# Order of TensorE's work inside an attention slot, and of the rotary prologue

## What was changed

In a slot TensorE's order was: scores 0, row maxima, values, transposed scores, scores 1, half projection, transposes, scores 2. It becomes: scores 0, row maxima, transposed scores, scores 1, scores 2, values, half projection, transposes. In the prologue the first two rotary groups are taken through to their planes before the third begins, on VectorE, ScalarE and GpSimd alike. In the first layer the raw x of the next batch element is loaded in four parts, in four slots, each with its own semaphore.

```diff
@@ sync
-                if split_x and s % 32 == 10 and s // 32 + 1 < B:
-                    c = s // 32 + 1
+                c, k = s // 32 + 1, s % 32 - 10
+                if split_x and c < B and 0 <= k < KT:
                     sp.wait_ge(plane_l, GROUPS_QK * c)
-                    load_raw(c, work[:, :, :].rearrange("p a t -> p (a t)"))
+                    sp.dma_start(work[:, k, :], xt_in[0][c][:, k, :]).then_inc(raw_in[k], 16)
@@ gpsimd
-                if n >= 1:
+                if n < 2:
+                    rest(n)
+                elif n > 2:
                     rest(n - 1)
@@ scalar
-                if n == 3:
+                if n == 4:
                     weights_hi(2)
                 if n < GROUPS_QK:
                     plane_high(n)
-                if n >= 1:
+                if n < 2:
+                    plane_middle(n)
+                elif n > 2:
                     plane_middle(n - 1)
...
-                    act.wait_ge(xraw_in, 16 * (c + 1))
+                    act.wait_ge(raw_in[k], 16 * c)
@@ vector
-            for n in range(GROUPS_QK + 2):
-                if n == 3:
+            def rope(n):
+                src, c = qk_bank(n), rope_b(n)
+                dve.wait_ge(qk_done, n + 1)
...
+            rope(0)
+            rope(1)
+            plane_low(0)
+            plane_low(1)
+            for n in range(2, GROUPS_QK):
+                rope(n)
+                if n == 2:
                     dve.wait_ge(const_in, 32)
                     dve.tensor_copy(identb[:, :], ident[:, :]).then_inc(consts, 1)
                     dve.tensor_copy(flat(masks), at[:, :]).then_inc(consts, 1)
+                if n >= 4:
+                    plane_low(n - 2)
                 if n == 6:
                     weights_lo(2)
...
+            plane_low(6)
+            plane_low(7)
             weights_lo(3)
@@ tensor
                     max_rows((s - 5) // 4)
-                Q, part = divmod(s - 11, 4)
-                if 0 <= Q < NQUADS and part < 3:
-                    values(Q, part)
                 if 0 <= s - LAG < NH:
                     scores_t(s - LAG)
                 if s < NH:
                     scores(s, 1)
+                    scores(s, 2)
+                Q, part = divmod(s - 11, 4)
+                if 0 <= Q < NQUADS and part < 3:
+                    values(Q, part)
                 if s % 2:
                     second_half(s - 1)
                 else:
...
                     transposes(i)
-                if s < NH:
-                    scores(s, 2)
```

More of the change, by code:

```diff
@@ L279, in attention_phase @@
         trig_in, const_in, consts, ones_set = sem("trig_in"), sem("const_in"), sem("consts"), sem("ones_set")
-        xraw_in, x_hi_done, x_split, x_loaded = sem("xraw_in"), sem("x_hi_done"), sem("x_split"), sem("x_loaded")
+        xraw_in, raw_in, x_hi_done, x_split, x_loaded = sem("xraw_in"), [sem(f"raw_in{k}") for k in range(KT)], sem("x_hi_done"), sem("x_split"), sem("x_loaded")
         qk_done, v_done, o_done, tr_done = sem("qk_done"), sem("v_done"), sem("o_done"), sem("tr_done")
@@ L685, in _ @@
             dve.wait_ge(trig_in, 32)
-            for n in range(GROUPS_QK + 2):
-                if n == 3:
+            def rope(n):
+                src, c = qk_bank(n), rope_b(n)
+                dve.wait_ge(qk_done, n + 1)
+                if n >= 4:
+                    dve.wait_ge(rope_sum, n - 3)
+                if n >= 6:
+                    dve.wait_ge(plane_l, n - 5)
+                dve.tensor_tensor(rope_a(n), src, cosr[:, :], ALU.mult).then_inc(rope_read, 1)
+                dve.tensor_tensor(c[0:64, :], src[64:P, :], sinr[0:64, :], ALU.mult).then_inc(rope_read, 1)
+                dve.tensor_tensor(c[64:P, :], src[0:64, :], sinr[64:P, :], ALU.mult).then_inc(rope_read, 1)
+            rope(0)
[5 more added lines that the diff above has]
+                if n == 2:
                     dve.wait_ge(const_in, 32)
```

## The program it belongs to

```python
x = layernorm(x + attn(x, wq, wk, wv, wo))         # rotary, causal softmax
x = layernorm(x + gated_ffn(x, W1, W3, W2))        # 512 -> 1792 -> 512
x = layernorm(x + attn(x, wq1, wk1, wv1, wo1))     # rotary, causal softmax
x = layernorm(x + x @ dequantised_nf4(w_idx).T + bias)

def attn(x, wq, wk, wv, wo):
    q, k, v = rotary(x @ wq.T), rotary(x @ wk.T), x @ wv.T     # per head
    p = softmax(where(causal, q @ k.T * 16 ** -0.5, -inf))
    return (p @ v) @ wo.T
```

## Baseline

| | |
|---|---|
| time, median of 3 | 1876.82 us (1874.08 to 1877.86) |
| profiled execution, its own time | 1880.16 us |
| its span | 1878.6 us |
| TensorE busy | 1568.1 us, 83% |
| VectorE busy | 976.6 us, 52% |
| GpSimd busy | 888.6 us, 47% |
| ScalarE busy | 712.4 us, 38% |
| exp of one head on ScalarE (L598) | 256 times, 1237 ns each |
| row maximum over 512 columns (L709) | 552 or 688 ns in the mean, by group |

### Profiler output for the unedited kernel

The page is one execution under the profiler, slowest core; times in us unless marked ns, Lnnn a source line. Parts: engine busy times, 40 slices in busy tenths (PEclk is TensorE's granted clock), DMA queues, the critical chain, the costliest instruction groups (busy, mean ns, idle before and its releaser), DMA issues. The chain is left out here.

```text
span 1878.6 us, 26965 instructions
## 1 busy us (share of the span) xinstructions
PE 1568.1 (83%) x9634; PEld 1057.8 (56%) x9634; DVE 976.6 (52%) x1777; ACT 712.4 (38%) x1018; POOL 888.6 (47%) x1340
## 2 busy tenths in 40 slices
PE   5778999999988189999999996567899899998754
PEld 4445555555544168878788785444555555555443
DVE  6655566566563489421312313465656656657215
ACT  3346546556544155211211211223553544544200
POOL 5236446446322388577686876421442532521132
PEclk9889999999998589999999998779999999999877
DMA  5544545645543790220401301533233353353185
GB/s 192 146 97 126 146 103 155 167 116 158 149 128 99 230 362 8 96 79 7 145 6 56 95 11 62 193 107 101 82 100 105 114 154 84 113 129 109 35 285 180
DMA packets 165176, 226.80 MB, mean 121 GB/s; under 512 B 17601, under 2 KB 127553, under 8 KB 160193
## 3 DMA queue, kind: packets, MB, share of 16 engines
q1 hardware_dynamic: 153184, 188.81, 35.0%
q0 software_dynamic: 6304, 31.46, 4.8%
q10 hardware_dynamic: 5568, 4.98, 0.8%
HBM read 155.17 MB, written 69.25 MB: 119 GB/s over the span
## 5 line engine op out<-in xcount | busy, mean ns | idle before, releaser
L598 ACT ACTIVATE a_pt<-a_ps 128x1280 f32<-128x1280 f32 x256 | 316.6, 1237 | 250.5 <-PE a_ps L971 248.5
L709 DVE TENSOR_REDUCE a_fm<-a_ps 128x1 f32<-128x512 f32 (+1 forms) x512 | 270.7, 552 | 212.8 <-PE a_ps L928 212.5
L922 PE MATMUL a_ps<-a_ks,a_qs 96*128 96x512 bf16 (+3 forms) x1024 | 247.9, 310 | 33.3 <-DVE a_fm L709 16.2
L965 PE MATMUL a_ps<-a_qs,a_ks 99*128 99x512 bf16 (+3 forms) x1024 | 234.8, 308 | 31.3 <-ACT a_pt L598 22.3
L709 DVE TENSOR_REDUCE a_bm<-a_ps 128x4 f32<-128x512 f32 x256 | 176.0, 688 | 114.2 <-PE a_ps L928 114.2
L965 PEld LDWEIGHTS a_ps<-a_qs,a_ks 99*128 99x128 bf16 x1024 | 91.6, 99 | 207.8 <-issue 97.0
L74 PE MATMUL f_ps<-f_x_hi,f_w_hi 128*128 128x512 f32 x448 | 178.1, 398 | 31.7 <-DVE f_w_lo L1297 21.4
L993 PE MATMUL a_pv<-a_pt,a_vaug 128*17 128x512 f32 (+3 forms) x2048 | 181.3, 449 | 14.7 <-ACT a_pt L598 14.7
L1200 POOL TENSOR_SCALAR f_code<-f_idx 128x128 f32<-128x128 int32 x240 | 181.1, 755 | 17.4
L928 PE MATMUL a_ps<-a_masks,a_identb 128*128 128x128 bf16 (+1 forms) x768 | 184.6, 243 | 0.0
L75 PE MATMUL f_ps<-f_x_lo,f_w_hi 128*128 128x512 f32 x448 | 176.9, 395 | 0.0
(11 more groups left out here) (191 smaller groups left out, 3252.0 us busy)
## 6 DMA issues: line engine op xcount, KB each, us to landing
a_qs<-q_planes SPq DMA_DIRECT2D x64, 192.0 KB
a_ks<-k_planes SPq DMA_DIRECT2D x64, 192.0 KB
a_wpiece<-in_w SPq DMA_DIRECT2D x84, 128.0 KB, 2.5
a_wpiece<-in_mean_w SPq DMA_DIRECT2D x84, 128.0 KB, 4.4
f_w_diff<-in_w SPq DMA_DIRECT2D x21, 512.0 KB, 8.9
f_w_base<-in_mean_w SPq DMA_DIRECT2D x21, 512.0 KB, 8.9
q_planes<-a_pl SPq DMA_DIRECT2D x24, 384.0 KB, 2.5
k_planes<-a_pl SPq DMA_DIRECT2D x24, 384.0 KB, 3.9
```

Of the source, the lines that this page charges most:

```text
L598: act.activation(pt[:, G % PTR, :], ps[1][:, 0:SC], ACT.Exp, scale=float(D) ** -0.5).then_inc(exp_done, 1)
L709: dve.tensor_reduce(out, ps[0][:, c0:c0 + n * k].rearrange("p (a k) -> p a k", k=k), AX.X, ALU.max).then_inc(s_read, 1)
L922: return pe.matmul(ps[0][:, S_AT[i]:S_AT[i] + P * (i + 1)], qs[0:ROWS, q % RING, c0 + i * P:c0 + (i + 1) * P], ks[0:ROWS, q % RING, c0:c0 ...
L965: return pe.matmul(ps[1][:, ST_AT[j]:ST_AT[j] + T - P * j], ks[0:rows, q % RING, c0 + j * P:c0 + (j + 1) * P], qs[0:rows, q % RING, c0 + P ...
```

## Measured

Slower: a run takes 0.6% more time than it did.

The changed kernel takes 1886.38 us in the median of 5 runs (1883.33 to 1887.41), the kernel before 1874.5 us in 5 runs (1870.38 to 1877.86); the ratio is 1.006, 95% interval 1.0042 to 1.0078. 41 us less were forecast.

What follows compares the result with a forecast made beforehand. TensorE bounds the attention phases (busy 92.62 of 100 us) with its arithmetic unchanged, so only waits can be won: 22 + 25 - 6 = 41 us less, giving 1836 us, range 1808 to 1866.

Steps and rivals of the forecast that it cites:

- the price of moving the value products: Attention slots: transposed scores lose the value products' cover, 1.05 us in the slot waiting for the maxima's DMA; 6 us added.
- the waits on exp: TensorE's waits on exp, 22.3 and 14.7 us, left unchanged: as much work as before lies between two transposed scores.
- The row maxima: TensorE's row maxima wait on the slot before's maxima on VectorE, 27.2 us in 62 waits; 22 us taken as gone.
- The wait for the swap: Next projection group waits for ScalarE's copy out of the shared bank, 31.6 us in 48 waits; 25 us taken as gone.
- The maxima's DMA: Transposed scores' waits in the slot with the maxima's DMA, 7.7 us in all before; 6 us added for lost cover.
- The rotary prologue: Reordered prologue sends the first planes off sooner but starts later groups later; counted as zero.
- The named way to the other side: Maxima's DMA late in nearly all 64 quads, exp waits grow: 47 us lost again, about 1895 us; chance of slower 0.08.

## Looking back

### Why the prediction was wrong

It expected 1836 us and the kernel takes 1886.4, 0.6% more than before.

**The main cause** is the place of the value products behind the score units. With the new slot order alone the kernel takes 1884.7 us; with the same order, but the value products in front of the transposed scores, 1845.6 us. Those 39 us ate the 31 us that the filler (the half projection) at the end of the slot gains by itself (1876.8 to 1845.6 us). These are differences of medians; the ratios to the kernel before, 1.0045 and 0.9859, make them 35 and 26 us.

**The step that failed** was the price of moving the value products. The prediction put 6 us on it, for the DMA of the maxima, and left the waits on exp as they were, since "as much work as before lies between two transposed scores"; the move cost 39 us. The amount of work is the same, but the argument took exp to start whenever its transposed scores are done. ScalarE also waits for value products: exp writes six tiles in turn and waits for the one that the last third of a quad's products (those of four heads, made in three slots) still reads, and the copy of the value projection waits for the products that read the old values. With the products behind, both wait in the very slot: in the changed kernel exp waits 81.7 us in 55 times, where it waited for none, and the copy 15.5 us for 8.6. ScalarE works in order, so a held copy also holds the exp behind it. In a value projection slot of the changed kernel's timeline:

```profile
1386.37 1.05 PE L1005 MATMUL a_pv<-a_pt,a_vaug 128*17 128x512 f32 x8
...
1387.55 0.60 ACT L581 ACTIVATE a_vaug<-a_pj 128x512 f32<-128x512 f32 x1 [3.96 <-PE a_pv L1005]
...
1388.57 1.23 ACT L600 ACTIVATE a_pt<-a_ps 128x1280 f32<-128x1280 f32 x1
...
1389.85 0.39 PE L977 MATMUL a_ps<-a_qs,a_ks 99*128 99x512 bf16 x1 [2.04 <-ACT a_pt L600]
```

The Trainium skill, "PSUM — Partial Sum Buffer", section "Engine vs sequencer instructions", calls ScalarE's queue a strict FIFO; these rows agree: the copy ends 3.96 us of idleness, exp comes after it and another ScalarE operation, TensorE waits 2.04 us. TensorE's waits show it in three places: transposed scores on exp 22.3 to 43.9 us; scores on the copied maxima 0.5 to 12.6 us, a wait that the sum did not have (the last third and the half projection had stood between the maxima and them; with the projection alone moved it was 4.6); and transposes on the copy, none to 3.1 us.

**How far this account reaches.** That the held ScalarE adds to the wait on exp is shown in the second attention phase. With a seventh tile there exp waited for no value product any more, and the transposed scores waited 10.1 us for exp instead of 18.2; with the copy moved behind exp as well it was 4.0, less than the 7.3 of the kernel before. Most of the time did not come back with it: the phase went from 595.5 to 592.9 and 588.1 us, while products in front, with the old prologue, made it 568.3 instead of 592.4. So letting go of ScalarE gave back 7 of some 24 us there, partly because TensorE then waited 8.5 us instead of 1.6 for the later copy. How the rest of the 39 us arises stays open.

The waits do not add up to the 39 us either. Between the two slot orders, products behind and in front, the span differs by 40.3 us (1883.0 and 1842.7). Of these 20.7 us are idle time of TensorE, and 19.6 us are counted as busy (1581.3 and 1561.7) for the same 9634 matmuls. What the busy part is made of is not shown. The entry into a projection right behind value products (last section) and a granted clock of 0.927 instead of 0.933 over the execution may be in it.

**How the loss divides.** With the last third of the products back in front the slot order took 1856.1 us, with the first two thirds 1866.3 us: gains of 28.6 and 18.4 us, together more than the 39. From the first to the last matmul of the two attention phases of the profiled executions, one for each order, they are 25.8 and 13.7 us of 39.3. The first gain lies in the query and key slots, the second in the value projection slots. With the last third in front exp waited for no product, and yet the transposed scores waited 39.9 us for it (43.3 with all behind); with the first two in front exp was held 81.7 us, as with all behind, and yet they waited only 29.3 us. That was not expected. Products in front of the transposed scores also cover their wait, as the prediction said of the DMA; that this is the rest is a guess, and no run separates it.

**The terms of the sum.** The row maxima gained 23.6 us (27.2 to 3.6), forecast 22: right. The wait for the swap, ScalarE's copy of a projection out of the shared bank, gained 12.5 us (31.6 to 19.1), forecast 25: half. The maxima's DMA cost 3.8 us (7.7 to 11.5), forecast 6: near, but 2.6 of it is a single wait (5.4 to 8.0). The two waits on exp, counted as unchanged, went from 37.0 to 46.6 us together (the value products' own fell from 14.7 to 2.7). In all TensorE's idle time stayed, 310.5 and 308.6 us of the span, where 41 us less were forecast, and its busy time grew by 8.1 us. The rotary prologue was counted as zero; with it and the raw loads alone the kernel took 1879.1 us for 1876.8, ratio 1.0025 (1.0004 to 1.0046). The first keys were waited for 7.5 us instead of 15.9, but VectorE idles for ScalarE's plane before the third group, and the first value projection waits 16.9 us for the last rotary multiply, for 0.9 before. The named way to the other side had the exp waits in it, as a side issue, and the DMA as the chief one; of the two the exp waits grew more.

### What to carry to other kernels

Before work is moved back in an engine's order, list who on other engines waits for its end, buffers that it frees included, and ask when in the slot they wait for it: a change that leaves the amount of cover the same can still hold another engine. In this kernel the work that frees buffers was better early and the work that only fills time better last. Two moves in one change can have opposite signs: here one was worth 31 us and the other cost 39, and only a run with one of them alone told them apart.

### What the runs showed of the hardware

Value products followed by an fp32 projection take about 0.1 us more than value products followed by transposed scores. Timeline before (a transposed score behind the products), then after (a projection):

```profile
1429.00 1.05 PE L993 MATMUL a_pv<-a_pt,a_vaug 128*17 128x512 f32 x8
1429.98 0.39 PE L965 MATMUL a_ps<-a_qs,a_ks 99*128 99x512 bf16 x1
1430.21 0.22 PE L971 MATMUL a_ps<-a_masks,a_identb 128*128 128x128 bf16 x1
```

```profile
1438.24 1.05 PE L1005 MATMUL a_pv<-a_pt,a_vaug 128*17 128x512 f32 x8
1439.22 0.50 PE L74 MATMUL a_pj<-a_wo_hi,a_at_hi 128*128 128x512 f32 x1
1439.56 0.40 PE L75 MATMUL a_pj<-a_wo_lo,a_at_hi 128*128 128x512 f32 x1
```

From the products' start to the second matmul behind them it is 1.21 us before and 1.32 us after, although a matmul of 512 columns follows another at 0.23 us in either stream. In the old order the projection came behind a mask, and its weights were loaded while the mask ran (rows of before: weight load L74 at 1426.93, mask at 1426.93, projection at 1426.96, its second matmul at 1427.28: 0.35 us, about the 0.11 that a mask of 256 columns and the 0.23 that a matmul of 512 take there); behind value products the load starts with its own matmul, at 1439.22. For the 126 such entries of the changed kernel this pair of rows gives an estimate of up to 14 us, 126 times 0.11; what they cost was not measured by itself.
